# A GRU that feeds a transformer block: the first group's LayerNorm and the first weights' split moved into the recurrence

## The chip, the cores and the metric

One core of a Trainium2 chip runs the whole kernel. The metric is the time of one execution on the device in microseconds (us). TensorE (PE) multiplies matrices, VectorE (DVE), ScalarE (ACT) and GpSimd (POOL) work on vectors, and SyncE (SP) issues DMA transfers. Each engine executes its own list of instructions in order, and they meet in semaphores.

## The reference

The input `x` has 64 sequences of 64 steps with 512 features; `cond` is one row of 512 per sequence. First a GRU runs over the steps, with `cond` as its initial state, and its states are added to `x`. Then comes a transformer block whose two LayerNorms and two gates are modulated by six products of `cond`, again with a residual around it:

```python
def cell(h, x):
    gi = x @ W_ih + b_ih
    gh = h @ W_hh + b_hh
    r = sigmoid(i_r + h_r); z = sigmoid(i_z + h_z)
    n = tanh(i_n + r * h_n)
    return (1 - z) * n + z * h
x = x + scan(cell, cond, x)
shift1, scale1, gate1, shift2, scale2, gate2 = split(cond @ ada_w + ada_b, 6)
x1 = ln(x) * (1 + scale1) + shift1
a = attention(x1 @ qkv_w + qkv_b) @ out_w + out_b
x2 = x + gate1 * a
y = gelu((ln(x2) * (1 + scale2) + shift2) @ ffn_w1 + ffn_b1) @ ffn_w2 + ffn_b2
out = x + (x2 + gate2 * y)
```

## The kernel before, in words

The kernel has two blocks, one after the other; all engines finish the first before any starts the second.

**recurrence** (from line 32) walks over the 64 time steps with all 64 sequences side by side. Steps go in pairs: a pair's rows of `x` (128 = 2 steps x 64 sequences) are loaded by SP (`load_pair`, L138), turned on TensorE (`turn_x`, L368), split into a high and a low part (ACT L242, DVE L291) and multiplied by the split input weights, three products for each of four slices (`project_x`, L374, 36 instructions a pair). In each step TensorE multiplies the turned state by the recurrent weights for the three gates (`project_h`, L383: in two halves of the array, 64 columns each, as the state has 64 rows), runs a part of the next pair's input projections, waits for the new state and turns it (`turn_h`, L363). VectorE forms the gates (L324 to L345), ScalarE takes sigmoid and tanh (L274 to L280) and copies the input projections out of PSUM (L250), and GpSimd adds biases (L203) and the residual (`add_res`, L210). SP stores each step's sum to `res_dram` (L177) and loads `x_res` and the pair after next. The loads of both weight matrices at the start go through SP with at most three outstanding (L156); the biases are issued between them. Behind them SP loads all six conditioning weights (L170, 1 MB each).

The six conditioning products (`project_cond`, L412 and L418) stand in the last two steps, 62 and 63, three each, between the gates and the turn of the state; in step 63 each waits for VectorE's take (L297, L303) of an earlier one. SP then stores the gates (L185), and the block ends when they have landed.

**transformer** works on four groups of 1024 tokens (16 sequences each). The order of all its work is one list, `all_steps`, that every engine walks through. It opens for group 0 with the LayerNorm of four tiles (128 tokens each) mixed with the splits of the first Q and K weight chunks: rows back from `res_dram` (L864), moments on VectorE (L1131, L1135), four small GpSimd operations for scale and shift (L946 to L953), the scale on ScalarE (L1037), four transposes on TensorE (L1260), factor and term from the conditioning on VectorE (L1145, L1147), high part on ScalarE (L1048), low part on VectorE (L1152). A weight chunk is 512 KB, cast on ScalarE (L980) and subtracted on VectorE (L1059). Then come the first projections, eight units of 12 products (L1163), mixed with the LayerNorm of the other four tiles, the first V unit, and the scores (L1225). Later groups have their LayerNorm mixed into the end of the group before. ScalarE opens the block with two loads of bias columns, element by element (L969, L970), and waits for them and for two other constants (L971).

## Time and profile before

| | us |
|---|---|
| median of 3 runs | 3060.36 |
| lowest to highest | 3059.68 to 3063.39 |
| the profiled execution | 3065.06 |
| its span, first to last instruction | 3063.3 |
| PE busy | 2996.0 |
| DVE busy | 1352.9 |
| ACT busy | 1041.3 |
| POOL busy | 492.6 |

The profile is of one execution. Its own time stands beside its span; the difference is what lies around the instructions. Times in the timeline are counted from the start of the span. An entry gives its start, its duration, the engine, the line of the kernel, the operation, what it writes and reads, and in brackets how long the engine was idle before it and what ended that. A group of several instructions in one line has "x" and their number, and its duration is that of the whole stretch. A matmul of plain 32-bit floats appears as two instructions.

### The profile page before, as it was taken

What the parts mean: (1) busy time and instruction counts of PE and PEld (TensorE: products, weight loads), DVE (VectorE), ACT (ScalarE), POOL (GpSimd) and SP (SyncE); (2) the same over time, 40 slices, a digit from 0 to 9 for tenths busy, and PEclk for the clock granted to TensorE, in tenths of its full rate; (3) what the DMA queues carried; (4) which work ended last, traced back from release to release, by engine and by line L of the source; (5) the groups of instructions that cost most, each with busy time, mean ns of one, the idle gap of its engine ahead of it and who ended that gap; (6) DMA issues with size and microseconds to landing.
All of it is one profiled execution on the core that took longest, in us unless ns stands there. A gap on an engine that the chain in (4) does not pass through costs nothing.

```text
span 3063.3 us, 49216 instructions
## 1 busy us (share of the span) xinstructions
PE 2996.0 (98%) x20497; PEld 2379.0 (78%) x20497; DVE 1352.9 (44%) x2125; ACT 1041.3 (34%) x1808; POOL 492.6 (16%) x681
## 2 busy tenths in 40 slices
PE   7999999995999999999999999999999999999999
PEld 5676766774888888878888888788888878888887
DVE  3444343434334464463345536434454363344633
ACT  3333333333322333342223433323333342333332
POOL 1232223221000121040002203100021040002302
PEclk9999999997999999999999999999999999999999
DMA  6111111114112233141112323211133141122321
GB/s 209 42 37 41 42 39 41 37 30 119 42 45 73 66 105 93 52 140 44 59 59 90 101 83 111 79 46 59 59 101 117 45 131 46 56 63 80 111 75 62
DMA packets 165888, 224.35 MB, mean 73 GB/s; under 512 B 22412, under 2 KB 97060, under 8 KB 165668
## 3 DMA queue, kind: packets, MB, share of 16 engines
q1 hardware_dynamic: 157444, 221.19, 23.6%
q8 instruction: 162, 2.65, 0.4%
q10 hardware_dynamic: 8224, 0.03, 0.2%
q14 instruction: 58, 0.48, 0.1%
HBM read 195.74 MB, written 25.43 MB: 72 GB/s over the span
## 4 chain that ended last, share of the span: by engine, by line
PE 70%; issue 4%; DVE 1%; POOL 1%; DMA 0%; ACT 0%; POOLq 0%; SPq 0%; DVEq 0%; ACTq 0%
PE ps_u L1163 64%; PE ps_pv L1251 2%; PE ps_s L1225 2%; PE ps_pt L1234 1%; PE ps_ln L1260 1%; DVE wv_lo L1059 0%; POOL y L962 0%; POOL y L965 0%; DVE tmp L1147 0%; DVE xnT_lo L1152 0%; DMA xr<-res_dram 0%; DMA kT<-gate_dram 0%; DVE tmp L1145 0%; ACT wv_hi L980 0%; POOL rstd L950 0%
## 5 line engine op out<-in xcount | busy, mean ns | idle before, releaser
L1163 PE MATMUL ps_u<-xnT_hi,wq_hi 128*128 128x512 f32 x768 | 308.7, 402 | 4.6 <-DVE xnT_lo L1152 4.6
L1163 PE MATMUL ps_u<-xnT_hi,wq_lo 128*128 128x512 f32 x768 | 300.4, 391 | 0.0
L1163 PE MATMUL ps_u<-xnT_lo,wq_hi 128*128 128x512 f32 x768 | 299.9, 390 | 0.0
L936 POOL TENSOR_TENSOR y<-y,gt 128x512 f32<-128x512 f32 x32 | 44.9, 1404 | 1354.6 <-DVE y L1113 1354.1
L1030 ACT CAST at_hi<-ps_pv 128x512 fp32r<-128x512 f32 x128 | 68.7, 589 | 546.9 <-PE ps_pv L1251 546.9
L1113 DVE TENSOR_TENSOR y<-ps_u,y 128x512 f32<-128x512 f32 x192 | 131.8, 688 | 229.7 <-PE ps_u L1163 229.7
L1163 PE MATMUL ps_u<-wo_hi,at_hi 128*128 128x512 f32 x576 | 224.9, 390 | 1.9 <-issue 1.9
L1163 PE MATMUL ps_u<-wo_hi,at_lo 128*128 128x512 f32 x576 | 224.1, 389 | 0.0
L1163 PE MATMUL ps_u<-wo_lo,at_hi 128*128 128x512 f32 x576 | 224.1, 389 | 0.0
L1163 PE MATMUL ps_u<-xnT_hi,wk_hi 128*128 128x512 f32 x512 | 205.9, 402 | 0.0
L1163 PE MATMUL ps_u<-wv_hi,xnT_hi 128*128 128x512 f32 x512 | 203.2, 397 | 1.6 <-DVE wv_lo L1059 1.6
L1008 ACT ACTIVATE v<-ps_u,f1b 128x512 f32<-128x512 f32 x128 | 88.2, 689 | 334.7 <-PE ps_u L1163 334.7
L1163 PE MATMUL ps_u<-xnT_hi,wk_lo 128*128 128x512 f32 x512 | 200.5, 392 | 0.0
L1163 PE MATMUL ps_u<-wv_hi,xnT_lo 128*128 128x512 f32 x512 | 199.7, 390 | 0.0
L1163 PE MATMUL ps_u<-xnT_lo,wk_hi 128*128 128x512 f32 x512 | 199.4, 390 | 0.0
L1163 PE MATMUL ps_u<-wv_lo,xnT_hi 128*128 128x512 f32 x512 | 199.2, 389 | 0.0
L1068 DVE TENSOR_TENSOR v<-ps_u,bv 128x512 f32<-128x512 f32 x128 | 87.7, 689 | 204.7 <-PE ps_u L1163 191.5
L1163 PEld LDWEIGHTS ps_u<-xnT_hi,wq_hi 128*128 128x128 f32 x768 | 144.4, 188 | 36.8 <-DVE wk_lo L1059 5.0
L1163 PEld LDWEIGHTS ps_u<-xnT_hi,wq_lo 128*128 128x128 f32 x768 | 144.6, 188 | 31.6
L1163 PEld LDWEIGHTS ps_u<-xnT_lo,wq_hi 128*128 128x128 f32 x768 | 144.8, 189 | 28.3
L1059 DVE TENSOR_TENSOR wq_lo<-raw,wq_hi 128x1024 fp32r<-128x1024 f32 x64 | 81.5, 1273 | 175.0 <-ACT wq_hi L980 174.9
L992 ACT ACTIVATE kT<-ps_u,qkvb 128x512 f32<-128x512 f32 x128 | 88.1, 688 | 207.4 <-PE ps_u L1163 207.4
(175 smaller groups left out, 6350.9 us busy)
## 6 DMA issues: line engine op xcount, KB each, us to landing
raw<-in_L_cond_qkv_w_dram SPq DMA_DIRECT2D x120, 512.0 KB, 3.7
raw<-in_L_cond_ffn_w_dram SPq DMA_DIRECT2D x64, 512.0 KB, 3.6
raw<-in_L_cond_out_w_dram SPq DMA_DIRECT2D x40, 512.0 KB, 3.5
xr<-res_dram SPq DMA_DIRECT2D x64, 256.0 KB, 2.8
x_pair<-in_x_dram SPq DMA_DIRECT2D x64, 128.0 KB, 2.7
x_res<-in_x_dram SPq DMA_DIRECT2D x128, 64.0 KB, 2.3
res_dram<-xh SPq DMA_DIRECT2D x128, 64.0 KB, 2.0
gt<-gate_dram SPq DMA_DIRECT2D x64, 128.0 KB, 3.1
```

Source lines behind the costliest of these rows:

```text
L936: nc.gpsimd.tensor_tensor(y[:, t, :], y[:, t, :], gt[n2 % 2][:], ALU.mult).then_inc(s_gated, 1)
L992: nc.scalar.activation((qT, kT)[w][i % 2][:, hd, :], bank(st)[:], ACT.Identity, bias=qkvb[:, w * H + q * HQ + hd:w * H + q * HQ + hd + 1]) ...
L1008: nc.scalar.activation(v_sb[n % 2][:], bank(st)[:], ACT.Gelu, bias=bias)
L1030: nc.scalar.copy(to[:, :, s, :], ps_pv[s][:].rearrange("p (x t) -> p x t", t=T)).then_inc(s_at_hi, 1)
L1059: nc.vector.tensor_tensor(dst[1], raw[n % RAW][:].rearrange("p (k n) -> p k n", k=k), dst[0].bitcast(F32), ALU.subtract).then_inc(s_w_lo, 1)
L1068: nc.vector.tensor_tensor(v_sb[t % 2][:], bank(st)[:], bv[:], ALU.add).then_inc(s_dve_took, 1)
L1113: done_y = nc.vector.tensor_tensor(y[:, t, :], bank(st)[:], bias[:] if first else y[:, t, :], ALU.add)
L1163: last = nc.tensor.matmul(bank(st)[:], a(ha, k), w(hw, k), start=(k == 0 and i == 0), stop=(k == KC - 1 and i == 2))
L1225: last = nc.tensor.matmul(ps_s[e * T:(e + 1) * T, col:col + T], q_half[:, 2 * c + e, tok:tok + T], k_half[:, 2 * c + e, tok:tok + T], star ...
L1234: last = nc.tensor.transpose(ps_pt[:, x * P:(x + 1) * P], soft[:, x * P:(x + 1) * P], ident[:])
L1251: last = nc.tensor.matmul(ps_pv[s][half * T:(half + 1) * T, to], v_sb[i][keys, d:d + T], pT[keys, x:x + T], start=True, stop=True)
L1260: last = nc.tensor.transpose(ps_ln[:, k * P:(k + 1) * P], xn[n % 2][:, k * P:(k + 1) * P], ident[:])
```

## The change

The LayerNorm of group 0 goes into the recurrence. A slot is 8 time steps of the group's 16 sequences, 128 rows. When a slot's eight steps are done, its rows are loaded, and over the following steps each engine does its part at a fixed place in its step: SP loads at step 8j + 7, VectorE's moments and GpSimd's four operations at 8j + 9, ScalarE's scale, TensorE's transposes and VectorE's factor and term at 8j + 11, the high part at 8j + 12 and the low part at 8j + 13. Seven slots run so; the eighth follows the last step, with its last two steps' rows taken from the sums in SBUF. The first Q and K chunks are loaded at step 61 and split after the last step, into the room of the input weights, which both blocks now share. The conditioning weights are loaded one per step from step 2 to 7; products 0 and 1 run in steps 7 and 9, each split in two halves of 64 columns; the two gate products are spread over steps 62 and 63, each in its own half; products 3 and 4 follow step 63. The bias columns come with the conditioning biases through one transpose of 88 rows. The weight loads of the start wait for the fifth before instead of the third. The last residual sum is done by VectorE. Sums are written in place (`m_t`, `an`, `e_t` go), which makes room.

```diff
+    def slot_at(s, offset):
+        j = (s - offset) // SLOT
+        return j if (s - offset) % SLOT == 0 and 0 <= j < SLOTS - 1 else None
...
+            def load_slot(j, steps):
+                for d in range(2):
+                    sp.wait_ge(s_store[d], 32 * (j * SLOT + steps) // 2)
+                wait(sp, s_ln_xn, j)
+                for i in range(steps):
+                    sp.dma_start(ln_x[i * SEQS:(i + 1) * SEQS, :], res_dram[0:SEQS, j * SLOT + i, :]).then_inc(s_ln_in, 16)
...
-                if c >= 3:
-                    sp.wait_ge((s_wraw + s_whh)[c - 3], 16)
+                if c >= 5:
+                    sp.wait_ge((s_wraw + s_whh)[c - 5], 16)
...
-            sp.dma_start(adab_rows[:], ada_b.rearrange("(r p) -> r p", p=P)).then_inc(s_rows, 16)
+            for first, rows, b in ((0, 24, ada_b), (24, 48, qkv_b), (72, 16, ffn_b1)):
+                sp.dma_start(bias_rows[first:first + rows, :], b.rearrange("(r p) -> r p", p=P)).then_inc(s_rows, 16)
...
+                if 2 <= s < 8:
+                    sp.wait_ge(s_wlo, KC)
+                    sp.dma_start(ada_raw[:, s - 2], ada_w[:, (s - 2) * D:(s - 1) * D].rearrange("(k p) n -> p k n", p=P))\
+                        .then_inc(s_ada_raw[s - 2], 16)
+                j = slot_at(s, SLOT - 1)
+                if j is not None:
+                    load_slot(j, SLOT)
...
+                if s == 2 * (PAIRS - 1) - 1:
+                    sp.wait_ge(s_ada_mm, 2)
+                    for n in range(4):
+                        sp.dma_start(raw_qk[n].rearrange("p (k n) -> p k n", k=KC), qk_chunk(n)[0]).then_inc(s_qk_raw[n], 16)
+                    load_slot(SLOTS - 1, SLOT - 2)
+                if s >= 2 * (PAIRS - 1):
+                    i = SLOT - 2 + d
+                    for c in range(2):
+                        sp.dma_start(ln_x[i * SEQS:(i + 1) * SEQS, fold(c)[1]], xh[d][c * B:c * B + SEQS, :])\
+                            .then_inc(s_ln_in, 16)
+            sp.wait_ge(s_ada, 4)
...
+                j = slot_at(s, SLOT + 1)
+                if j is not None:
+                    pool.wait_ge(s_gi[R], s + 2)
+                    scale_of(j)
+                    pool.wait_ge(s_ln_shift, j + 1)
             pool.wait_ge(s_gi[Z], T)
-            add_res(T - 1)
+            scale_of(SLOTS - 1)
...
+            def take_slot(j):
+                act.wait_ge(s_ln_aff, j + 1)
+                nc.scalar.copy(slot_columns(xT[0], j), slot_rows(ln_t)).then_inc(s_ln_hi, 1)
+            def scale_slot(j):
+                act.wait_ge(s_ln_shift, j + 1)
+                wait(act, s_ln_T, j)
+                nc.scalar.activation(ln_xn[:], ln_x[:], ACT.Identity, bias=shift_by[:], scale=rstd[:]).then_inc(s_ln_xn, 1)
...
+                j = slot_at(s, SLOT + 4)
+                if j is not None:
+                    take_slot(j)
...
+                j = slot_at(s, SLOT + 3)
+                if j is not None:
+                    scale_slot(j)
...
+            act.wait_ge(s_gi_mm, 3 * PAIRS)
+            for n in range(4):
+                act.wait_ge(s_qk_raw[n], 16)
+                nc.scalar.copy(qk_chunk(n)[1], raw_qk[n].rearrange("p (k n) -> p k n", k=KC)).then_inc(s_qk_hi, 1)
+            scale_slot(SLOTS - 1)
+            take_slot(SLOTS - 1)
...
+            def moments(j):
+                dve.wait_ge(s_ln_in, 16 * (SLOT * (j + 1) + (2 if j == SLOTS - 1 else 0)))
+                nc.vector.bn_stats(stat[:], ln_x[:]).then_inc(s_ln_moments, 1)
+                dve.wait_ge(s_ln_moments, j + 1)
+                dve.nop(nofuse=True)
+                wait(dve, s_ln_shift, j)
+                nc.vector.bn_aggr(mv[:], stat[:]).then_inc(s_ln_mv, 1)
...
+            def slot_factor(j):
+                dve.wait_ge(s_ln_T, j + 1)
+                wait(dve, s_ln_lo, j)
+                nc.vector.tensor_tensor(slot_rows(ln_t), slot_rows(ps_xT), ada_term(1), ALU.mult).then_inc(s_ln_scaled, 1)
...
+            def lower_qk(n):
+                _, hi, lo = qk_chunk(n)
+                dve.wait_ge(s_qk_hi, n + 1)
+                nc.vector.tensor_tensor(lo, raw_qk[n].rearrange("p (k n) -> p k n", k=KC), hi.bitcast(F32), ALU.subtract)\
+                    .then_inc(s_qk_lo, 1)
...
+                j = slot_at(s, SLOT + 5)
+                if j is not None:
+                    slot_low(j)
+                j = slot_at(s, SLOT + 1)
+                if j is not None:
+                    moments(j)
...
+                j = slot_at(s, SLOT + 3)
+                if j is not None:
+                    slot_factor(j)
                 if s + 1 < T:
                     take_hT(s + 1)
+                if j is not None:
+                    slot_shift(j)
...
+                if s in (7, 9):
+                    i = (s - 7) // 2
+                    dve.wait_ge(s_ada_mm, i + 1)
+                    take_ada(i)
+            dve.wait_ge(s_h, T)
+            dve.wait_ge(s_xres[1], 32 * PAIRS)
+            dve.wait_ge(s_store[1], 32 * (PAIRS - 1))
+            nc.vector.tensor_tensor(xh[1][:], x_res[1][:], h[1][:], ALU.add).then_inc(s_xh, 1)
+            lower_qk(0)
+            dve.wait_ge(s_adab, 2 * 16)
+            dve.wait_ge(s_ada_mm, 3)
+            nc.vector.tensor_tensor(gate_sb[:], ps_ada[2][:], adab_gate[:], ALU.add).then_inc(s_ada, 2)
+            lower_qk(1)
+            moments(SLOTS - 1)
+            lower_qk(2)
+            lower_qk(3)
+            for n, i in enumerate((3, 4)):
+                dve.wait_ge(s_ada_mm, 4 + n)
+                take_ada(i)
+            slot_factor(SLOTS - 1)
+            slot_shift(SLOTS - 1)
+            slot_low(SLOTS - 1)
...
+                pe.wait_ge(s_ada_raw[i], 16)
+                for c in range(KC):
                     for k in range(KC):
-                        last = nc.tensor.matmul(ps_ada[i % 3][rows, :], condT[:, k, :], ada_raw[:, i, k, :],
+                        for half in range(2):
+                            at = c * P + half * B
+                            last = nc.tensor.matmul(ps_ada[i][half * B:(half + 1) * B, c * B:(c + 1) * B],
+                                                    ada_raw[:, i, k, at:at + B], condT[:, k, :],
+                                                    start=(k == 0), stop=(k == KC - 1))
+                last.then_inc(s_ada_mm, 1)
+            def project_gates(ks):
+                for k in ks:
+                    for n, i in enumerate((2, 5)):
+                        last = nc.tensor.matmul(ps_ada[i][n * B:(n + 1) * B, :], condT[:, k, :], ada_raw[:, i, k, :],
                                                 start=(k == 0), stop=(k == KC - 1))
-                last.then_inc(s_ada_mm, 1)
+                if ks[-1] == KC - 1:
+                    last.then_inc(s_ada_mm, 1)
+            def turn_slot(j):
+                pe.wait_ge(s_ln_xn, j + 1)
+                for k in range(KC):
+                    last = nc.tensor.transpose(ps_xT[:, k * P:(k + 1) * P], ln_xn[:, k * P:(k + 1) * P], ident[:])
+                last.then_inc(s_ln_T, 1)
...
+                    if s in (8, 10):
+                        pe.wait_ge(s_ada, (s - 6) // 2)
+                    j = slot_at(s, SLOT + 4)
+                    if j is not None:
+                        pe.wait_ge(s_ln_scaled, j + 1)
                     turn_x(p + 1)
...
+                if s in (7, 9):
+                    pe.wait_ge(s_xT_lo, p + 2)
+                    project_cond((s - 7) // 2)
+                j = slot_at(s, SLOT + 3)
+                if j is not None:
+                    pe.wait_ge(s_xT_lo, p + 2)
+                    turn_slot(j)
...
-                        pe.wait_ge(s_ada_raw, 6 * 16)
-                        for g in (R, N, Z):
-                            pe.wait_ge(s_gi_raw[g], p + 1)
-                        pe.wait_ge(s_xT_lo, p + 1)
-                    for i in range(3 * d, 3 * d + 3):
-                        if d == 1:
-                            pe.wait_ge(s_ada, i - 2)
-                        project_cond(i)
+                        for i in (2, 5):
+                            pe.wait_ge(s_ada_raw[i], 16)
+                        pe.wait_ge(s_gi_raw[R], PAIRS)
+                    project_gates((2 * d, 2 * d + 1))
...
+            for i, g in ((3, N), (4, Z)):
+                pe.wait_ge(s_gi_raw[g], PAIRS)
+                project_cond(i)
+            turn_slot(SLOTS - 1)
...
-        yield from mix([("P", g, 0, j) for j in range(8)], ln_slots(g, 1, [4, 5, 6, 7]),
+        yield from mix([("P", g, 0, j) for j in range(8)], ln_slots(g, 1, [4, 5, 6, 7]) if g else [],
                        [[]] * 3 + split(g, ("V", 0), 0) + [[]] + split(g, ("V", 0), 1))
         yield ("bv", g, 0)
     def all_steps():
-        side = split(0, ("Q", 0), 0, 1) + split(0, ("K", 0), 0, 1)
-        for n, slot in enumerate(ln_slots(0, 1, [0, 1, 2, 3])):
-            yield from slot
-            if n >= 3:
-                yield from side[n - 3]
...
-            act.dma_start(qkvb[:], qkv_b.rearrange("(c p) -> p c", p=P), allow_slow_non_contiguous=True).then_inc(s_const, 16)
-            act.dma_start(f1b[:], ffn_b1.rearrange("(c p) -> p c", p=P), allow_slow_non_contiguous=True).then_inc(s_const, 16)
-            act.wait_ge(s_const, 64)
```

## Rows read from the trace of the kernel before

**Rows 1.** Timeline, an odd step: start us, us, engine; bracket: idle before, its end.

```profile
352.45 0.43 DVE L324 TENSOR_TENSOR ar<-ps_gate_r,gi_r 128x256 f32<-128x256 f32 x1 [2.99 <-PE ps_gate_r L383]
...
355.69 0.42 ACT L278 ACTIVATE n_t<-an 128x256 f32<-128x256 f32 x1 [2.37 <-DVE an L332]
...
357.27 0.42 DVE L345 TENSOR_TENSOR h<-e_t,n_t 128x256 f32<-128x256 f32 x1
...
357.91 0.74 POOL L210 TENSOR_TENSOR xh<-x_res,h 128x256 f32<-128x256 f32 x1 [6.33 <-issue]
...
358.65 0.27 PE L363 MATMUL ps_hT<-ident,h 128*128 128x128 f32 x1
...
359.07 0.29 DVE L288 COPY hT<-ps_gate_z 128x128 f32<-128x128 f32 x1 [1.38 <-PE ps_gate_z L363]
...
360.25 0.60 PE L368 MATMUL ps_xT<-ident,x_pair 128*128 128x128 f32 x4
```

**Rows 2.** The same view, the last two steps of the recurrence.

```profile
669.49 0.77 PE L412 MATMUL ps_gi_r<-condT,raw 128*128 128x64 f32 x5
...
671.17 0.42 DVE L345 TENSOR_TENSOR h<-e_t,n_t 128x256 f32<-128x256 f32 x1
...
680.35 0.33 PE L363 MATMUL ps_hT<-ident,h 128*128 128x128 f32 x1
...
687.85 0.43 DVE L345 TENSOR_TENSOR h<-e_t,n_t 128x256 f32<-128x256 f32 x1
...
693.66 3.65 PE L418 MATMUL ps_xT<-raw,condT 128*64 128x512 f32 x8
...
698.06 1.08 SPq L185 DMA_DIRECT2D gate_dram<-gate_sb  x2
```

**Rows 3.** The same view, the transformer's head.

```profile
701.40 0.84 SPq L864 DMA_DIRECT2D xr<-res_dram  x2
...
704.49 0.69 DVE L1131 BATCH_NORM_STATS2 stat<-xr 128x6 f32<-128x512 f32 x1 [6.45 <-DMA xr<-res_dram]
...
706.53 0.19 POOL L953 TENSOR_TENSOR shift_by<-less_mean,rstd 128x1 f32<-128x1 f32 x1
...
715.62 1.52 ACT L1037 ACTIVATE xn<-xr,shift_by,rstd 128x512 f32<-128x512 f32 x2 [28.26 <-DMA b<-in_L_cond_ffn_b_dram]
...
720.01 0.66 DVE L1152 TENSOR_TENSOR xnT_lo<-tmp,xnT_hi 128x512 fp32r<-128x512 f32 x1
...
731.97 0.76 PE L1163 MATMUL ps_u<-xnT_hi,wq_hi 128*128 128x512 f32 x1 [4.63 <-DVE xnT_lo L1152]
```

**Rows 4.** The same view, VectorE and GpSimd side by side.

```profile
749.55 1.20 DVE L1059 TENSOR_TENSOR wv_lo<-raw,wv_hi 128x1024 fp32r<-128x1024 f32 x1
...
749.71 1.08 POOL L946 TENSOR_TENSOR veps<-mv,eps 128x1 f32<-128x1 f32 x1 [3.67 <-DVE mv L1135]
```

**Rows 5.** The chain that ended last, after the first projections: start us, us.

```profile
753.72 8.19 PE ps_u L1163 x36
...
761.91 1.08 PE ps_s L1225 x32
```

**Rows 6.** Timeline again: states of steps 1, 2, 32; the third x pair.

```profile
46.60 0.43 DVE L345 TENSOR_TENSOR h<-e_t,n_t 128x256 f32<-128x256 f32 x1
...
53.46 1.09 PE L368 MATMUL ps_xT<-ident,x_pair 128*128 128x128 f32 x4 [3.55 <-DMA x_pair<-in_x_dram]
...
63.83 0.43 DVE L345 TENSOR_TENSOR h<-e_t,n_t 128x256 f32<-128x256 f32 x1
...
367.80 0.43 DVE L345 TENSOR_TENSOR h<-e_t,n_t 128x256 f32<-128x256 f32 x1
```

**Rows 7.** Busy time by stretch, weights loading; last columns: PEclk, DMA share, GB/s.

```profile
20.00:22.00 2.00, 2.00 (x13) 1.51 (x12) 0.00 (x0) 1.47 (x4) 0.00 (x0) 1.00 1.05 306
```

**Rows 8.** Timeline, step 0 waiting for recurrent weights.

```profile
31.61 1.12 PE L383 MATMUL ps_gate_r<-whh,hT 128*64 128x256 f32 x4 [1.99 <-DMA whh<-in_L_cond_W_hh_dram]
```

**Rows 9.** The page, DMA issues: count, KB each, us to landing.

```profile
res_dram<-xh SPq DMA_DIRECT2D x128, 64.0 KB, 2.0
```

More of the change, by code:

```diff
@@ L56, in sem @@
             return ctx.enter_context(nc.semaphore(name))
-        wih_hi = sb("wih_hi", [P, KC, G3], F32R)
-        wih_lo = sb("wih_lo", [P, KC, G3], F32R)
+        wih_hi, wih_lo = (t[:].rearrange("p (k n) -> p k n", k=KC) for t in shared)
+        wq, wk, _ = weights_shared(shared)
         whh = sb("whh", [P, KC, G3])
@@ L64, in recurrence @@
         ada_raw = raw[:].rearrange("p (i k n) -> p i k n", i=6, k=KC)
+        raw_qk = [raw[:, n * 2 * D:(n + 1) * 2 * D] for n in range(4)]
         bias_r, bias_z, bias_r_hh, bias_z_hh, bias_n, bias_hn = (
@@ L125, in recurrence, with slot_columns, slot_rows, qk_chunk @@
         condT_v = condT[:].rearrange("p (c i) b -> p i c b", c=2)
+        def slot_columns(t, j):
+            return t[:].rearrange("p k (b t) -> p k t b", t=T)[:, :, j * SLOT:(j + 1) * SLOT, :]
+        def slot_rows(a):
+            return a[:].rearrange("p (k t b) -> p k t b", k=KC, b=SEQS)
+        def qk_chunk(n):
+            cols = slice(n % 2 * 256, (n % 2 + 1) * 256)
+            first = (0, qkv_w.shape[1] // 3)[n // 2] + n % 2 * 256
+            return (qkv_w[:, first:first + 256].rearrange("(k p) n -> p k n", p=P),
+                    *(w[:, :, cols] for w in (wq, wk)[n // 2]))
         block = ctx.enter_context(nc.Block())
@@ L1112, in _ @@
                         dve.wait_ge(s_xn, place[("norm", g, 2, t)] + 1)
-                    done_y = nc.vector.tensor_tensor(y[:, t, :], bank(st)[:], bias[:] if first else y[:, t, :], ALU.add)
+                    done_y = nc.vector.tensor_tensor(y[:, t, :], bank(st)[:], bias if first else y[:, t, :], ALU.add)
                     done_y.then_inc(s_dve_took, 1)
```

145 lines of the change are left out of this document (82 added, 63 removed).

## The prediction, made before the changed kernel ran

> **What bounds it now.** I read four views. The page first: TensorE is busy for 98% of the span, with one hole in the first 800 us. The timeline of a step of the recurrence next [rows 1]: VectorE finishes the new state at 357.69 (357.27 + 0.42), but TensorE turns it only at 358.65, because it still has input projections in its queue. So a step is bound by TensorE's own list, by about 1 us in an odd step, and the other engines wait: VectorE 2.99 us ahead of the first gate and 1.38 us ahead of its copy of the turned state, ScalarE 2.37 us ahead of the tanh, GpSimd 6.33 us ahead of the residual add. That is room for LayerNorm pieces, except for what TensorE itself has to do. A step takes 10.1 us (367.80 to 671.17 is 30 steps) [rows 2, 6].
>
> Third, the last two steps [rows 2]. In step 62 the state is done at 671.59, but three conditioning products run from 669.49 to the turn at 680.35. In step 63 the state is done at 688.28; three more products, then the gate store at 698.06, keep the block open. Fourth, the transformer's head [rows 3]: its first instruction is at 701.40, ScalarE's first LayerNorm scale at 715.62, behind the slow loads of the bias columns (28.26 us of idle, ended by the load of the FFN bias), and the first projection at 731.97. From the last state to the first projection: 43.7 us. That is the hole.
>
> **Part by part.** Signs are of the time; the sum is against the profiled execution, 3065.06 us.
>
> *Weights at the start, five loads outstanding instead of three.* Step 0 waits for the last recurrent weights, at 31.61 [rows 8]. But the DMA engines are already full meanwhile (share 1.05 at 306 GB/s [rows 7]), so asking earlier adds no bandwidth; only the conditioning weights no longer share the last microseconds. Bounds: nothing, since full engines gain nothing from a longer queue, and 5 us, about the waits before step 0's products (1.99 us for the last of them [rows 8]) with the half-speed products after them. Nearest row is the full engines: −1.
>
> *Conditioning weights loaded one per step from step 2 on.* Before, 6 MB of them stand ahead of the third x pair: TensorE waits 3.55 us for it at 53.46, then runs cold. State to state from step 1 to 2 is 17.2 us (46.60 to 63.83) where the same kind of step later takes 10.5 (357.27 to 367.80) [rows 1, 6]. That goes: −6.7. On SP's queue each of these loads adds one issue per step, behind that step's stores and loads; SP waits for the state most of a step, so it is hidden.
>
> *Conditioning products 0 and 1 in steps 7 and 9, in half-width pairs.* They stand between the gates and the turn on TensorE, so they are paid in full. 64 instructions of 64 weights by 64 columns in alternating halves; the same shape, the score products, takes 1.08 us for 32 [rows 5]: 2.2 each. Upper bound: no faster than before, 3.6 each (669.49 to 680.35 is three, the last 3.65 [rows 2]). Take +4.3, up to +7.2. VectorE's takes follow the copy of the state, ahead of the next turn of x, in its idle time.
>
> *Seven LayerNorm slots in the recurrence.* Each puts four transposes on TensorE: 0.60 us for four [rows 1], about 0.5 if the drain of the last overlaps what follows (an estimate). 7 x 0.5 = +3.5; below that nothing, if the later turn of the state had slack, and twice that with a wait at each. The rest has cover: moments (0.69 + about 0.2 [rows 3]) in VectorE's 2.99; the factor (0.7) in its 1.38, since the turn is now 0.5 later still; the scale (0.76 of the pair at 715.62) in ScalarE's 2.37; GpSimd's four in 6.33 [rows 1, 3]. Behind the moments on VectorE stand the first gate's sum and all that follows it, so rows that land late hold the step; a cover that fails costs its length seven times. SP waits for the step's stores (2.0 to land [rows 9]) and issues eight loads, 0.55 each by the pair at 698.06 [rows 2]: with its other four transfers some 8 us of a 10.1 us step; queued behind them are the next step's stores and x loads, which still have a step to land.
>
> *At nothing:* sums written in place, the transpose of 88 bias rows for 24 in step 1 (0.2 us of TensorE at most), GpSimd's three fills ahead of its first wait.
>
> *Steps 62 and 63.* The two gate products go into the two halves. The 8 instructions of one took 3.65 [rows 2], that is 0.43 each (to the end of the last); if neighbours overlap, step 62's half of the work takes 1.7 from 669.49, to 671.2, and the state is ready at 671.6. The turn follows at once, at 671.7 instead of 680.35: −8.7 (−7.1 if they don't overlap).
>
> *From the last state to the first projection.* After it: xh on VectorE 0.5; SP issues two stores and two row loads, 0.55 each [rows 2], and 2.0 to land [rows 9], so 4.5 after the state. Moments to shift took 2.23 (704.49 to 706.72 [rows 3]). Here VectorE subtracts two weight chunks just then, and beside such a 1.20 us subtraction GpSimd's first operation took 1.08 where another of its kind took 0.19 [rows 3, 4]: +0.9, so 7.6. Scale to low half took 5.05 in the head, its first cold transposes among it (715.62 to 720.67 [rows 3]): 12.7. ScalarE's and VectorE's four weight chunks (1.20 each [rows 4]), the gate sums and the last two products fit beside this. The block's change: the second gate store was issued at 698.6, lands by 700.6 [rows 9], next block 701.40 [rows 3]: 0.8. First projection 13.5 to 14 after the state instead of 43.7: −29.9. Bounds 12 and 18, the upper with strided copies at twice their price, a second blocked GpSimd operation and a slower entry.
>
> By the Trainium skill (SBUF — State Buffer, "SBUF: two separate sides") a VectorE operation with two SBUF inputs and a GpSimd operation that reads SBUF shut each other out for a whole instruction. The 1.08 us row agrees; by the rule at its worst both subtractions go ahead, 2.4 instead of 0.9, and the sum would be 1.5 smaller.
>
> *First projections without LayerNorm between them.* From first projection to first scores: 29.9 now (731.97 to 761.91). Nine units of 12 products at 8.19 / 36 are 24.6 [rows 3, 5]. Of the 5.3 between, a part is the slow cold start (0.76 for the first product [rows 3]), which stays; the four tiles' transposes (2 us or more) and the waits go: −3.6, bounds −2 and −5.3.
>
> Sum: −1 − 6.7 + 4.3 + 3.5 − 8.7 − 29.9 − 3.6 = −42.1, so 3023.0 in the profiled execution. That one is 4.7 us above the median of the runs shown; from the median, 3060.36 − 42.1 = 3018.3. I forecast 3018. About 0.2% (6 us) is what a measurement of this kernel can tell from no change.
>
> **Rivals.**
> *Covers fail.* The pieces are counted into idle time that is average; a slot's moments, factor, scale, copy and low half are some 3.7 us. Exposed in full in seven slots, +26: 3044; half exposed, 3031. For it: the rows load is issued late in a step and moments wait for it on VectorE, in order. Against: 2.99 us of room there [rows 1]. 0.15.
> *The start is shortened.* If the throttle of three, not the engines, held the weights, −4 more: 3014. Against: share 1.05 [rows 7]. 0.12.
> *The halves don't run side by side.* Then the change isn't what it says: twice as many instructions at the old pace, 7.2 us for each of the two products in steps 7 and 9 (+10), and step 62 exposed (+1.6): 3030. Against: [rows 5]. 0.08.
> *Slower.* SP's queue becomes the bound. If the slot loads and the wait for the stores ahead of them hold SP beyond a step (10.1 us; I count 8), the next x pair comes late, and such a miss has a price here: 3.55 us of stall and, of 6.7 in all, 3.1 of cold clock behind it [rows 6]. SP held 5 us too long is 8.1 a slot, seven slots 57: 3075. 0.03.
>
> **How the numbers follow.** Forecast 0.62, the others as given. The likeliest case with its terms off by what is usual, not all at their bounds together, spans some 3009 to 3026; the range goes up to 3034 to take in the halves and the lesser part of failing covers, and down to 3008 for the start. All but the last lie below the median by over 0.2%: faster 0.96, same 0.01, slower 0.03.
>
> **What would show it.** Right: no wait for the x pair in step 2 and a state there near 10.5 us after step 1's; steps of slots longer by about 0.5 us, steps 7 and 9 by 2.2; the turn of step 62 within 0.2 us of its state; first projection 13 to 15 us after the last state, ScalarE without a wait for bias columns; first scores 26 us later. Wrong: VectorE idle on the slot's rows load ahead of its moments, steps of 11 us or more in each slot, or an x pair landing late.

## The result and the profile after

The changed kernel takes 3019.98 us (median of 4 runs, 3019.13 to 3021.72), the kernel before 3061.38 in runs beside it: a ratio of 0.9865, 95% interval 0.9848 to 0.9882, or 41.4 us. The prediction was 3018, in a range of 3008 to 3034. The profiled execution of the kernel after took 3021.72 us (span 3019.9), 43.3 less than that of before; the terms below are compared with that difference. It is 1.9 larger than that of the medians, because the profiled execution of before lies 3.7 us above its median and that of after 1.7.

The page of the kernel after shows TensorE busy for 99% of the span instead of 98%. Its idle time fell from 67.3 us (3063.3 less 2996.0) to 39.9, its busy time by 16.0.

```profile
PE 2980.0 (99%) x20625; PEld 2370.1 (78%) x20625; DVE 1356.4 (45%) x2125; ACT 1044.7 (35%) x1808; POOL 497.0 (16%) x683
```

The time is best followed by the new state, `h` on VectorE, once a step: start in us, duration, engine, line. First the timeline of the start. The kernel before wrote the first state at 37.53; its states of steps 1 and 2 stand in [rows 6], and its last wait for recurrent weights in [rows 8].

```profile
37.53 0.42 DVE L345 TENSOR_TENSOR h<-e_t,n_t 128x256 f32<-128x256 f32 x1
```

```profile
29.85 0.65 PE L550 MATMUL ps_gate_r<-whh,hT 128*64 128x256 f32 x4 [1.95 <-DMA whh<-in_L_cond_W_hh_dram]
...
35.30 0.42 DVE L491 TENSOR_TENSOR h<-dd,n_t 128x256 f32<-128x256 f32 x1
...
44.36 0.43 DVE L491 TENSOR_TENSOR h<-dd,n_t 128x256 f32<-128x256 f32 x1
...
54.96 0.43 DVE L491 TENSOR_TENSOR h<-dd,n_t 128x256 f32<-128x256 f32 x1
```

The weights' last wait ends 1.8 us earlier, at 29.85 instead of 31.61, the first state comes 2.2 us earlier, and step 2 takes 10.6 us (44.36 to 54.96) instead of 17.2: TensorE does not wait for the third x pair any more.

The next rows are of the recurrence's middle: SP's loads for the first slot, the step with conditioning product 0 (states of steps 7 and 8), and the transposes of a slot in step 27, between the states of steps 26, 27 and 28.

```profile
105.15 0.42 DVE L491 TENSOR_TENSOR h<-dd,n_t 128x256 f32<-128x256 f32 x1
...
109.96 3.66 SPq L195 DMA_DIRECT2D ln_x<-res_dram  x8
...
117.57 0.43 DVE L491 TENSOR_TENSOR h<-dd,n_t 128x256 f32<-128x256 f32 x1
...
302.49 0.43 DVE L491 TENSOR_TENSOR h<-dd,n_t 128x256 f32<-128x256 f32 x1
...
310.71 0.66 PE L599 MATMUL ps_xT<-ident,ln_xn 128*128 128x128 f32 x4
...
312.19 0.42 DVE L491 TENSOR_TENSOR h<-dd,n_t 128x256 f32<-128x256 f32 x1
...
323.15 0.42 DVE L491 TENSOR_TENSOR h<-dd,n_t 128x256 f32<-128x256 f32 x1
```

From 105.15 to 117.57 is 12.42 us for a step that takes 10.55 without a conditioning product: +1.87, and the same again two steps later. In the slot, the step up to 312.19 takes 9.70 us like any other odd step, and the one after it 10.96 instead of 10.55. Four of the seven slots look like this. In the other three the same 0.41 lies otherwise on neighbouring steps: steps 11 and 12 take 9.93 and 10.73, steps 19 and 20 9.92 and 10.74, steps 58 to 60 11.08, 9.17 and 10.96. It fits the four transposes of 310.71, drawn out over 0.66 us, which push TensorE's list back. The timeline of the end of the recurrence and the entry into the transformer answers to [rows 2, 3]:

```profile
666.77 1.89 PE L591 MATMUL ps_gi_r<-raw,condT 128*64 128x512 f32 x8
...
668.56 0.43 DVE L491 TENSOR_TENSOR h<-dd,n_t 128x256 f32<-128x256 f32 x1
...
669.04 0.33 PE L530 MATMUL ps_hT<-ident,h 128*128 128x128 f32 x1 [0.38 <-DVE h L491]
...
676.54 0.42 DVE L491 TENSOR_TENSOR h<-dd,n_t 128x256 f32<-128x256 f32 x1
676.67 2.03 PE L582 MATMUL ps_gi_n<-condT,raw 128*64 128x64 f32 x64
...
681.08 0.69 DVE L417 BATCH_NORM_STATS2 ln_stat<-ln_x 128x6 f32<-128x512 f32 x1 [0.79 <-DMA ln_x<-xh]
...
681.98 2.33 DVE L443 TENSOR_TENSOR shared_lo<-raw,shared_hi 128x1024 fp32r<-128x1024 f32 x2
682.20 1.01 POOL L277 TENSOR_TENSOR ln_veps<-ln_mv,ln_eps 128x1 f32<-128x1 f32 x1 [10.67 <-DVE ln_mv L421]
683.17 1.18 POOL L278 TENSOR_TENSOR ln_less_mean<-ln_mv,ln_minus 128x1 f32<-128x1 f32 x1
...
685.16 0.81 ACT L364 ACTIVATE ln_xn<-ln_x,ln_shift_by,ln_rstd 128x512 f32<-128x512 f32 x1 [5.33 <-POOL ln_shift_by L284]
...
688.63 1.05 ACT L359 CAST xnT_hi<-ln_t 128x512 fp32r<-128x512 f32 x1 [2.66 <-DVE ln_t L433]
689.72 1.10 DVE L437 TENSOR_TENSOR xnT_lo<-ln_t,xnT_hi 128x512 fp32r<-128x512 f32 x1 [1.12 <-ACT xnT_hi L359]
...
691.15 0.77 PE L1347 MATMUL ps_u<-xnT_hi,shared_hi 128*128 128x512 f32 x1 [4.01 <-PEq L73]
```

The eight instructions of the two gate products, in alternating halves, take 1.89 us; eight of the same shape in one half took 3.65 [rows 2]. The state of step 62 is turned 0.06 us after it is done (668.98 to 669.04); step 63 takes 7.98 us (668.56 to 676.54) instead of 16.7. From the end of the last state, 676.96, to the first projection, 691.15, are 14.2 us instead of 43.7. ScalarE's wait for bias columns is gone; it waits for GpSimd's shift now. The chain that ended last goes on from there in two steps, against [rows 5]:

```profile
691.15 27.17 PE ps_u L1347 x108
718.33 1.08 PE ps_s L1409 x32
```

From first projection to first scores are 27.2 us instead of 29.9. The rest of the transformer keeps its length: the first scores stand 43.6 us earlier (761.91 to 718.33), the end of the span 43.4 (3063.3 to 3019.9). So the whole effect lies ahead of the scores.

| part | predicted | measured |
|---|---|---|
| start, to the first state | −1 | −2.2 |
| step 2, wait for the x pair | −6.7 | −6.6 |
| products 0 and 1 | +4.3 | +3.7 |
| seven slots | +3.5 | +2.9 |
| steps 62 and 63 | −8.7 | −8.7 |
| last state to first projection | −29.9 | −29.5 |
| first projection to first scores | −3.6 | −2.8 |
| sum | −42.1 | −43.2 |

Of the 43.6 us to the first scores the table leaves 0.4: 0.2 in step 3 (9.70 instead of 9.89), the rest in small differences of single steps.

### The profile page after: what moved, and what is told of

It is laid out like the page before. It is cut to its first block, busy times and chain, and to the rows that moved or that the text cites. A ratio compares the mean times of both kernels' runs of the same rounds, so it can differ in the third digit from the quotient of the medians.

```text
span 3019.9 us, 49529 instructions
## 1 busy us (share of the span) xinstructions
PE 2980.0 (99%) x20625; PEld 2370.1 (78%) x20625; DVE 1356.4 (45%) x2125; ACT 1044.7 (35%) x1808; POOL 497.0 (16%) x683
## 4 chain that ended last, share of the span: by engine, by line
PE 44%; issue 27%; POOL 4%; DMA 1%; DVE 1%; SPq 0%; ACT 0%; POOLq 0%; DVEq 0%; ACTq 0%
PE ps_u L1347 39%; PE ps_s L1409 2%; PE ps_pv L1435 2%; POOL y L1149 1%; PE ps_pt L1418 1%; POOL y L1123 1%; DMA gt<-gate_dram 1%; POOL y L1152 0%; POOL y L1126 0%; POOL xr L1143 0%; DMA res_dram<-xr 0%; POOL rstd L1137 0%; PE ps_ln L1444 0%; DVE shared_lo L1243 0%; POOL veps L1133 0%
## 5 line engine op out<-in xcount | busy, mean ns | idle before, releaser
L1347 PE MATMUL ps_u<-xnT_hi,shared_hi 128*128 128x512 f32 x2048 | 698.5, 398 | 4.0 <-PEq L73 4.0
L1347 PE MATMUL ps_u<-xnT_lo,shared_hi 128*128 128x512 f32 x1280 | 500.2, 391 | 0.0
L1347 PEld LDWEIGHTS ps_u<-xnT_hi,shared_hi 128*128 128x128 f32 x2048 | 385.8, 188 | 86.6 <-issue 4.4
L1347 PE MATMUL ps_u<-shared_lo,xnT_hi 128*128 128x512 f32 x1024 | 319.4, 393 | 1.4 <-DVE shared_lo L1243 1.4
L1347 PE MATMUL ps_u<-xnT_hi,shared_lo 128*128 128x512 f32 x768 | 284.6, 391 | 0.0
L1347 PEld LDWEIGHTS ps_u<-xnT_lo,shared_hi 128*128 128x128 f32 x1280 | 241.3, 189 | 47.2
L1347 PEld LDWEIGHTS ps_u<-shared_lo,xnT_hi 128*128 128x128 f32 x1024 | 189.3, 188 | 43.8 <-issue 5.7
L1347 PE MATMUL ps_u<-shared_lo,xnT_lo 128*128 128x512 f32 x512 | 199.7, 390 | 0.0
L1347 PEld LDWEIGHTS ps_u<-xnT_hi,shared_lo 128*128 128x128 f32 x768 | 144.1, 188 | 30.4
L550 PE MATMUL ps_gate_r<-whh,hT 128*64 128x256 f32 x1024 | 125.2, 386 | 2.9 <-DMA whh<-in_L_cond_W_hh_dram 2.7
```

The costliest lines, as they stand in the source:

```text
L550: last = nc.tensor.matmul(ps_gate[g][fold(c)[0], 0:HD], hT[:, k, :], whh[:, k, first:first + HD], start=(k == 0), stop=(k == KC - 1))
L1347: last = nc.tensor.matmul(bank(st)[:], a(ha, k), w(hw, k), start=(k == 0 and i == 0), stop=(k == KC - 1 and i == 2))
```

## The experiments

What was left to settle was whether the terms come out right for the reasons given: the start, the third x pair, the halves of the array, the head's two causes (slow columns, late LayerNorm), the covers, SP's queue, and the order in the tail. "First state" and "first projection" are read as above, from the profile of each kernel.

### Three outstanding weight loads

```diff
-                if c >= 5:
-                    sp.wait_ge((s_wraw + s_whh)[c - 5], 16)
+                if c >= 3:
+                    sp.wait_ge((s_wraw + s_whh)[c - 3], 16)
```

> The changed kernel with the weight loads of the start held at three outstanding again. My theory (the DMA engines are full, and what came earlier came because the conditioning loads no longer queue behind the weights): the first state stays at 35.7 us, within 0.4. Rival (the throttle of three held the weights): the first state back at about 37.9, +2.2, and the rest of the recurrence shifted by as much.

A single run took 3023.62 us. The first state is at 37.86, and everything behind it is shifted by the same amount (first projection at 693.70 instead of 691.15). The timeline:

```profile
31.94 1.12 PE L550 MATMUL ps_gate_r<-whh,hT 128*64 128x256 f32 x4 [2.26 <-DMA whh<-in_L_cond_W_hh_dram]
...
37.86 0.42 DVE L491 TENSOR_TENSOR h<-dd,n_t 128x256 f32<-128x256 f32 x1
```

In the nine profiles of this study with five or all outstanding the first state came at 34.55 to 36.58 us (mean 35.6), in the three with three outstanding at 36.87 to 37.86 (mean 37.4): 1.8 us apart, with ranges that don't meet. So the throttle of three did hold the weights back, as the rival had it, and "asking earlier adds no bandwidth" falls. How it held them the windows view does not show. The rows of 6 to 28 us, kernel after and then this one (the last three columns are the granted clock, the DMA share and GB/s):

```profile
6.00:28.00 22.00, 15.72 (x76) 11.49 (x76) 8.68 (x9) 11.11 (x16) 0.03 (x1) 1.00 1.01 318
```

```profile
6.00:28.00 22.00, 13.41 (x64) 9.89 (x64) 7.83 (x6) 11.18 (x17) 0.00 (x0) 1.00 1.02 301
```

The DMA engines were as busy with three outstanding as with five, a share of 1.02 against 1.01, and yet moved fewer bytes, 301 GB/s against 318; the kernel before moved 312 at 1.01, some of it conditioning weights. No shorter stretch shows the throttle leaving the engines idle: at 10 to 12 us three outstanding moved 356 GB/s at a share of 0.95 and five 421 at 1.03, but at 12 to 14 us it was the other way round, 314 at 0.92 against 229 at 0.86. So the share of [rows 7] was typical of the start; what it did not tell is how many bytes it stands for. Why that differs stays open.

### No throttle at all

This kernel has the tail of the section "Row loads first, small sums first" too, and the wait of `c >= 5` taken out.

```diff
-                if c >= 5:
-                    sp.wait_ge((s_wraw + s_whh)[c - 5], 16)
```

> The kernel after with both edits of the reordered tail (row loads ahead of stores, small sums ahead of subtractions), and SP's wait for the fifth-last weight load taken out altogether, so that it issues all eight weight loads as fast as it can. Theory (what the throttle of three cost was SP's waiting between issues, and at five the engines are the limit): the first state comes within 0.5 us of the mean of the kernels with five outstanding, 35.5 us, so between 35.0 and 36.0. Rival (the throttle still holds at five): the first state comes another 1 us or more earlier, at 34.5 us or before. The rest as in the kernel with the reordered tail: 11.7 us from the last state to the first projection. Total by theory 3018, by the rival 3016 to 3017.

3017.89 us (4 runs), ratio to before 0.9857, interval 0.984 to 0.9873. The first state is at 35.63, inside the theory's bounds. SP's timeline shows why nothing more comes of it: it issues the last weights at the same time without any wait, since it has the biases to issue between them; in the kernel before, with three outstanding, that was at 20.73. The row of the last weights, first with five outstanding, then without a throttle:

```profile
16.83 0.58 SPq L213 DMA_DIRECT2D whh<-in_L_cond_W_hh_dram  x1
```

```profile
16.76 0.58 SPq L211 DMA_DIRECT2D whh<-in_L_cond_W_hh_dram  x1
```

### Conditioning weights at the start

The loads of steps 2 to 7 go back to where they stood, ahead of the loop; all else stays as after.

```diff
+            sp.wait_ge(s_wlo, KC)
+            for i in range(6):
+                sp.dma_start(ada_raw[:, i], ada_w[:, i * D:(i + 1) * D]...).then_inc(s_ada_raw[i], 16)
             for s in range(T):
...
-                if 2 <= s < 8:
...
```

> The changed kernel with all six conditioning weights loaded ahead of the first step again. My theory: the third x pair comes behind 6 MB again, step 2 takes about 17 us instead of 10.6, and the first state comes 1 to 2 us later; in all +6.6 to +8.5 us, 3027 to 3029. Rival (the stall at step 2 came from something else): step 2 stays at 10.6 and the time within 2 us.

3026.17 us (4 runs, 3025.25 to 3027.38), ratio to before 0.9884, interval 0.9869 to 0.9898. The wait is back (timeline):

```profile
44.64 0.42 DVE L491 TENSOR_TENSOR h<-dd,n_t 128x256 f32<-128x256 f32 x1
50.77 1.08 PE L535 MATMUL ps_xT<-ident,x_pair 128*128 128x128 f32 x4 [2.91 <-DMA x_pair<-in_x_dram]
...
61.07 0.42 DVE L491 TENSOR_TENSOR h<-dd,n_t 128x256 f32<-128x256 f32 x1
```

Step 2 takes 16.4 us, 5.8 more than after, and the state of step 63 comes 6.3 us later: this term has the cause that the prediction gave it. The first state, at 35.58, is where the other kernels with five outstanding have it, so the part of the expectation that had it 1 to 2 us later is wrong: the conditioning loads cost the first state nothing by sharing the engines, and that was the reason given for the −1.

### Whole products instead of halves

```diff
-                        for half in range(2):
-                            at = c * P + half * B
-                            last = nc.tensor.matmul(ps_ada[i][half * B:(half + 1) * B, c * B:(c + 1) * B], ...
+                        last = nc.tensor.matmul(ps_ada[i][:, c * B:(c + 1) * B], ...
```

> The changed kernel with the four separate conditioning products over the whole array, 32 instructions of 128 weights instead of 64 of 64. Theory (the halves run side by side, and a product in steps 7 and 9 is paid in full): the states of steps 8 and 10 come 14.2 us after the ones before, instead of 12.4, +1.8 each, 3.6 in all; the products after the last step stay hidden. Rival (halves bring nothing, the instructions' number is what counts): 12.4 or less.

A single run took 3025.65 us. The group of the two products in the lines view (busy time in us, mean ns of one):

```profile
L580 PE MATMUL ps_xT<-condT,raw 128*128 128x64 f32 x64 | 7.6, 276 | 0.0
```

The states of steps 8 and 10 come 14.11 us behind the one before (106.44 to 120.55 for the first), 1.69 more than with halves. 64 full instructions take 7.6 us; the 128 half ones take 4.1 after (L582 of `ps_xT`, 222 ns each). So a product in alternating halves takes about half the time of a whole one, as it should if neighbouring halves run side by side; the gate products of step 62 show it at equal shape and number (1.89 us against 3.65). Its first state came at 36.58, so of the total only some 3.4 us are the products. Products 3 and 4 cost nothing either way: from last state to first projection it is the same to 0.03 us.

### The kernel before with its columns through a transpose

The opposite test: the change's small part alone. The bias columns ride on the conditioning biases' transpose (88 rows), and the two element-wise loads go; LayerNorm and split stay in the head.

```diff
-            act.dma_start(qkvb[:], qkv_b.rearrange("(c p) -> p c", p=P), allow_slow_non_contiguous=True)...
-            act.dma_start(f1b[:], ffn_b1.rearrange("(c p) -> p c", p=P), allow_slow_non_contiguous=True)...
-            act.wait_ge(s_const, 64)
...
+                    nc.tensor.transpose(ps_gate[N][:, 0:88], bias_rows[:], ident[0:88, 0:88])...
```

> The kernel before with one part of the change: the bias columns through one transpose in step 1, no element-wise loads and no wait for constants at the transformer's head. Theory (the slow loads held the head's whole chain): the first scale starts near 706.8 instead of 715.6 and the first projection near 723 instead of 732: -8.8, 3052. Rival (the chain goes on to wait for rows and weight chunks): less than 5 us gained. By either, most of the 29.5 us between last state and first projection came from moving the LayerNorm and the split.

3058.59 us (10 runs) against 3062.25, ratio 0.999, interval 0.998 to 1.0. The first scale starts 5.0 us into the block (705.41) instead of 14.2, as the theory had it, but the first projection gains only 5.6 us (38.05 after the last state instead of 43.7):

```profile
705.41 0.81 ACT L1036 ACTIVATE xn<-xr,shift_by,rstd 128x512 f32<-128x512 f32 x1 [19.04 <-POOL shift_by L955]
...
706.25 9.95 SPq L866 DMA_DIRECT2D xr<-res_dram  x3
...
712.49 0.69 DVE L1130 BATCH_NORM_STATS2 stat<-xr 128x6 f32<-128x512 f32 x1 [3.64 <-DMA xr<-res_dram]
...
725.35 0.77 PE L1162 MATMUL ps_u<-xnT_hi,wq_hi 128*128 128x512 f32 x1 [4.63 <-DVE xnT_lo L1151]
```

VectorE has the next rows late, 3.64 us idle ahead of 712.49. SP issued their load at 706.25, right after ScalarE's scale (705.41 + 0.81) freed the buffer, and it took 6.2 us to land, where the median of this block's first six row loads is 3.2: the first weights and two bias rows were under way beside it, at a DMA share of 1.07 from 706.2 to 709. So the slow columns were the last of several waits in a row, and without them the next one shows. The other 24 of the 29.5 us came from the rest of the change, above all the LayerNorm and the split taken out of the head. The moved conditioning products have a part in it: here as before the transformer opens 13.1 us after the last state, behind three products and the gate store. No run takes the two apart.

### Twice and four times the slot's loads

Each row load of a slot is cut into n pieces along the columns; the bytes stay.

```diff
-                    sp.dma_start(ln_x[i * SEQS:(i + 1) * SEQS, :], res_dram[0:SEQS, j * SLOT + i, :]).then_inc(s_ln_in, 16)
+                    for q in range(n):
+                        part = slice(q * D // n, (q + 1) * D // n)
+                        sp.dma_start(ln_x[i * SEQS:(i + 1) * SEQS, part], res_dram[0:SEQS, j * SLOT + i, part])...
```

n = 2:

> The changed kernel with each slot's row loads cut in two, 16 transfers per slot instead of 8 (3.7 us more on SP's queue in each of seven steps). Theory (SP has room up to a step, 10.1 us): SP's work in such a step grows from some 6.5 to some 10.2 us; no or little cost, under 1 us a slot. Rival (SP's queue is at its limit): the x pair or the rows come late, 3 us or more a slot, over 20 in all.

n = 4:

> The same with 32 transfers per slot (11 us more on SP's queue). Theory: now SP's work in such a step is some 17 us, well over a step; VectorE waits for the rows ahead of its moments, about 5 us a slot, 30 to 45 us in all, 3050 to 3065. Rival (the queue's length doesn't matter, since rows and x pairs have a second step to land): within 5 us of 3020.

With 16 loads (8.41 us of SP in the first slot instead of 3.66) no step changes; a single run took 3020.70 us. With 32 loads the kernel takes 3061.83 us (10 runs), ratio to before 0.9997, interval 0.9987 to 1.0006: the whole gain is gone. The odd steps with a slot's moments take 13.3 to 15.2 us instead of 9.70. One of them in the timeline, and the slots' sum in the view of waits (us in all, times, longest):

```profile
195.76 15.88 SPq L197 DMA_DIRECT2D ln_x<-res_dram  x32
202.26 0.43 DVE L494 TENSOR_TENSOR h<-dd,n_t 128x256 f32<-128x256 f32 x1
...
212.96 0.69 DVE L420 BATCH_NORM_STATS2 ln_stat<-ln_x 128x6 f32<-128x512 f32 x1 [8.81 <-DMA ln_x<-res_dram]
...
217.19 0.42 DVE L494 TENSOR_TENSOR h<-dd,n_t 128x256 f32<-128x256 f32 x1
```

```profile
DVE ln_stat L420 <- DMA ln_x<-res_dram: 59.4, 7, 9.1
```

SP is held for 15.88 us, more than a step and a half; the rows land late, VectorE waits 8.81 us for them in order, and the step's gates stand behind it. This is the slower rival's place, SP beyond a step, with about 5.2 us a slot (36.6 us more from the first state to the last, over seven; the tail takes another 3.5). But the price is paid at the moments on VectorE, not at the x pair: TensorE waited for the first pair at the start alone, 4.3 us, as after (4.1). A part is the clock: TensorE, idle for 4.17 us ahead of the turn at 217.67, then ran at a granted clock of 0.50 until 222.0 (windows view), and the step behind took 11.81 us instead of 10.55. The limit lies between 8.4 and 15.9 us of loads, and the kernel uses 3.7.

### The factor twice

VectorE's factor, 0.68 us, is also written into a scratch tile, ahead of the real one, in every slot.

```diff
+                nc.vector.tensor_tensor(slot_rows(again), slot_rows(ps_xT), ada_term(1), ALU.mult).then_inc(s_again, 1)
                 nc.vector.tensor_tensor(slot_rows(ln_t), slot_rows(ps_xT), ada_term(1), ALU.mult).then_inc(s_ln_scaled, 1)
```

> The changed kernel with the slot's factor on VectorE done twice (0.69 us more between the new state and its turned copy, the output of the first thrown away). Theory (it lies in VectorE's idle time of 1.38 and the 0.4 that the transposes added): no cost in steps 8j + 11, at most 0.2 each. Rival (the cover is used up): +0.7 per slot, 4.8 in all.

A single run took 3021.79 us, and every slot costs the same 0.41 to 0.42 us as in the kernel after; from first to last state the two kernels agree to 0.01 us. The timeline of the slot at step 27:

```profile
312.70 0.68 DVE L431 TENSOR_TENSOR again<-ps_xT,adaT 128x512 f32<-128x512 f32 x1
...
314.57 0.29 DVE L404 COPY hT<-ps_gate_z 128x128 f32<-128x128 f32 x1 [0.59 <-PE ps_gate_z L533]
```

VectorE still waits 0.59 us for the turned state at 314.57. After the last state, where nothing covers it, the same operation costs 0.6 us (first projection 14.76 after the last state). So this cover holds with room to spare.

### Columns in a row

The high and low halves are written to 128 neighbouring columns instead of 8 out of every 64. The rows then stand in another order, which this kernel leaves uncorrected.

```diff
-            return t[:].rearrange("p k (b t) -> p k t b", t=T)[:, :, j * SLOT:(j + 1) * SLOT, :]
+            return t[:, :, j * P:(j + 1) * P].rearrange("p k (t b) -> p k t b", b=SEQS)
```

> The kernel after, with the high and low half of each LayerNorm slot written to 128 neighbouring columns, instead of 8 neighbouring ones out of every 64; the rows so stand in another order, which is left out of account: only time is looked at. Theory (the dearer copies are the price of the strided pattern): ScalarE's high half takes 0.61 us as in the kernel before instead of 1.05, VectorE's low half about 0.7 instead of 1.10, and the first projection comes 0.8 to 0.9 us nearer to the last state, at 13.3 us instead of 14.2. No step of the recurrence changes, since both stand in idle time there. Rival (the copies are dear because of what runs beside them, or of how the tile is read): 1.05 and 1.10 as before, 14.2 us.

A single run took 3021.39 us, with a first state at 36.16. The tail's two copies and the first projection in the timeline; the last state ended at 677.84:

```profile
689.51 0.62 ACT L359 CAST xnT_hi<-ln_t 128x512 fp32r<-128x512 f32 x1 [2.66 <-DVE ln_t L433]
690.16 0.69 DVE L437 TENSOR_TENSOR xnT_lo<-ln_t,xnT_hi 128x512 fp32r<-128x512 f32 x1 [0.68 <-ACT xnT_hi L359]
...
691.18 0.77 PE L1347 MATMUL ps_u<-xnT_hi,shared_hi 128*128 128x512 f32 x1 [3.16 <-PEq L73]
```

0.62 and 0.69 us instead of 1.05 and 1.10, and 13.3 us instead of 14.2 to the first projection. So in the tail the strided pattern is the whole price of the dearer copies. In the lines view over all eight slots ScalarE's mean falls the same way (1083 to 620 ns), VectorE's from 1374 to 909 ns only; what the rest of that is, beside the recurrence's other work, stays open, and it costs nothing there.

### Row loads first, small sums first

Two edits of order in the tail. SP issues the row loads of steps 62 and 63 ahead of the stores, and VectorE does the two conditioning sums ahead of its last two weight chunks and starts these only when GpSimd has the shift.

```diff
+                if s >= 2 * (PAIRS - 1):
+                    i = SLOT - 2 + d
+                    for c in range(2):
+                        sp.dma_start(ln_x[i * SEQS:(i + 1) * SEQS, fold(c)[1]], xh[d][c * B:c * B + SEQS, :])...
                 for c in range(2):
                     parts, cols = fold(c)
                     sp.dma_start(res_dram[:, s, cols], xh[d][parts, :]).then_inc(s_store[d], 16)
...
             moments(SLOTS - 1)
-            lower_qk(2)
-            lower_qk(3)
             for n, i in enumerate((3, 4)):
                 dve.wait_ge(s_ada_mm, 4 + n)
                 take_ada(i)
+            dve.wait_ge(s_ln_shift, SLOTS)
+            lower_qk(2)
+            lower_qk(3)
             slot_factor(SLOTS - 1)
```

> The changed kernel with another order after the last state: SP issues the last two steps' row loads ahead of their stores, and VectorE takes the two conditioning products right after the moments and subtracts weight chunks 2 and 3 only once GpSimd's four operations are done. Theory (GpSimd was shut out by the subtractions, 2.9 us from first operation to last instead of 1.1): moments 0.8 earlier, shift 1.8 earlier, first projection 2 to 2.6 us earlier than 14.2 after the last state; 3017.5. Rival (the chain has another end, such as the subtractions themselves now ahead of the factor): less than 1 us.

3017.98 us (4 runs, 3017.61 to 3020.35), ratio to before 0.9854, interval 0.9838 to 0.9871. From last state to first projection 11.7 us instead of 14.2:

```profile
680.11 0.68 DVE L417 BATCH_NORM_STATS2 ln_stat<-ln_x 128x6 f32<-128x512 f32 x1
...
681.23 0.19 POOL L277 TENSOR_TENSOR ln_veps<-ln_mv,ln_eps 128x1 f32<-128x1 f32 x1 [9.79 <-DVE ln_mv L421]
...
682.14 0.19 POOL L284 TENSOR_TENSOR ln_shift_by<-ln_less_mean,ln_rstd 128x1 f32<-128x1 f32 x1
...
688.61 0.77 PE L1348 MATMUL ps_u<-xnT_hi,shared_hi 128*128 128x512 f32 x1 [4.27 <-PEq L73]
```

The moments come 3.24 us after the last state instead of 4.12, and GpSimd needs 1.1 us for its four operations (681.23 to 682.33) instead of 2.9. This beats both kernels in the trace; 2.4 us is less than the total time can tell, and the intervals of the two ratios overlap. The two edits were not run apart.

## Why the prediction was right

**Step 2, steps 62 and 63** came to within 0.1 us, and the first of them was isolated: putting the six loads back brings the wait back. In both, the rows of before held the price itself: a stall, and products between a finished state and its turn.

**The slots** cost 0.41 each against 0.5. All covers that were named held, and the cost is where the prediction had it: the doubled factor and the doubled loads are free, while the four transposes on TensorE are paid. The rival of failing covers is out.

**Products 0 and 1** cost 1.87 each against 2.2. The price taken from the score products, "the same shape" (1.08 us for 32, 0.034 each), was a little high: 64 conditioning instructions take 2.03 (676.67 above), 0.032 each. The other half of the miss is that the step grows by 0.16 less than they take. The rival that the halves don't run side by side is out.

**From last state to first projection**, 14.2 against 13.5 to 14, is right in sum, with the columns' share measured apart (5.6 us), but partly by luck: it holds two errors up and two down. The moments started 4.1 us after the state, not 4.5. GpSimd's four operations took 2.9 us, where the step "+0.9" allowed for one blocked operation; the rows of 682.20 and 683.17 show two, 1.01 and 1.18, each beside a subtraction. The Trainium skill (SBUF — State Buffer, "SBUF: two separate sides") has this pair shut each other out for a whole instruction; the prediction weighed its worst case, 2.4 us instead of 0.9, and did not take it. The trace agrees with the rule: clear of the subtractions, the first of the two takes 0.19 (681.23 in the reordered tail), and all four 1.1. Scale to low half took 5.7 instead of 5.05: the copies were taken at the contiguous price, and the strided one, 0.85 us more, stood only in the upper bound. The block's change took 0.3 (690.82 to 691.15) instead of 0.8.

On the strided copies the Trainium skill has a rule as well (Vector Engine (DVE) Microarchitecture Reference, section "5.2 Measured stream behaviour on trn2"): a port runs at full rate only over runs of at least two adjacent 4-byte words, and with a hop at every element takes 1.7 to 2.5 ns for each column of elements instead of 1.05, by measurements of another operation. The runs here agree: in the tail 512 columns took 0.69 us in a row and 1.10 with every element 256 bytes from the last, 1.3 against 2.1 ns each. ScalarE's cast pays as well, 1.05 us instead of 0.62.

**First projection to first scores** gained 2.8, not 3.6. All that lay between the products went, as forecast: the 27.2 us are the 24.6 of the prediction's 108 products and a slow start of 2.6. The term that is off is the cold start, which "stays". The windows of the first 6 us from the first projection on: before, after, the kernel before with its columns through a transpose, and the kernel with the factor twice (last columns: granted clock, DMA share, GB/s):

```profile
731.97:737.97 6.00, 6.00 (x19) 4.79 (x20) 2.65 (x5) 0.69 (x1) 2.04 (x8) 0.71 0.64 178
```

```profile
691.15:697.15 6.00, 6.00 (x16) 4.80 (x17) 0.00 (x0) 0.60 (x1) 0.26 (x3) 0.57 0.59 182
```

```profile
725.35:731.35 6.00, 6.00 (x16) 4.79 (x17) 2.65 (x5) 0.58 (x1) 2.05 (x8) 0.57 0.60 178
```

```profile
691.89:697.89 6.00, 6.00 (x17) 4.77 (x18) 0.00 (x0) 0.69 (x1) 0.26 (x3) 0.63 0.66 178
```

A mean of 0.71 is half clock (1.2 of 2.4 GHz) for 3.5 of the 6 us, 0.57 for 5.2. Half speed costs half of that: 1.7 us before, 2.6 after, and the difference is the 0.8 that is missing. But the rows do not put it down to the change. The kernel before with transposed columns has the same LayerNorm transposes ahead of its first projection as the kernel before, and 0.57 like the kernel after. The ten kernels with the new head, the same instructions in all, lie between 0.63 (4.4 us, 26.8 to the first scores) and 0.50 (all 6 us, 27.6). So this start differs between executions by as much as is missing, and what decides its length stays open.

**The start** is the one step whose reasons failed. That the DMA engines are full was right: a share of 1.01 from 6 to 28 us before and after. But "asking earlier adds no bandwidth" does not follow from it: with five outstanding instead of three nearly the same share stood for 318 GB/s instead of 301, and the first state came 1.8 us earlier in the mean. The gain that was allowed, of conditioning weights that no longer share the last microseconds, is not there: with them back at the start the first state is at 35.58. The rival, that the throttle held the weights, has the effect right; its size, 4 us beyond the forecast, was too large: the measured −2.2 is 1.2 beyond it. The slower rival had its place right and its point far enough away: 15.9 us of loads in a slot undo the change, 3.7 are free and so are 8.4.

## What to carry to other kernels

Before pieces are moved into a recurrence, count what each engine waits for in one step, and charge in full only what goes on the engine that the others wait for; here a slot has 5.5 us of LayerNorm work on VectorE and ScalarE (in the slot of step 27) and cost 0.4. When one wait is removed from a head, look for the next in the row: the slow column loads alone gave 5.6 of 29.5 us. After such a move, look once more at the order in the new tail, where nothing is covered: two swaps there gave another 2.4 us.

## What was not expected of the hardware

A DMA share near 1 does not fix the rate: from 6 to 28 us, at a share of 1.02 and 1.01, the engines moved 301 GB/s with three loads outstanding and 318 with five, and the first state came 1.8 us earlier in the mean. A cast on ScalarE and a subtraction on VectorE that write elements 256 bytes apart (the subtraction reads one operand so too) took 1.6 to 1.7 times as long as in a row (1.05 against 0.62 us, 1.10 against 0.69). And a GpSimd operation on 128 x 1 elements, 0.19 us by itself, took over 1 us twice in succession beside VectorE's subtractions.
